# A decoder's second stage: attention scores in three bfloat16 products, and each batch's inputs made inside the loop

**Profile.** How to read it: one execution, slowest core, us unless ns; L and a number is a source line. 1 busy time by engine, 2 the same in 40 slices (tenths; PEclk the granted TensorE clock), 3 DMA queues, 4 the chain that set the end, 5 groups by cost and what they waited for, 6 DMA issues and landing times. The chain is left out here.

```text
span 2617.9 us, 45448 instructions
## 1 busy us (share of the span) xinstructions
PE 2136.7 (82%) x17118; PEld 1353.6 (52%) x17118; DVE 1705.1 (65%) x3355; ACT 1187.5 (45%) x2200; POOL 859.2 (33%) x649
## 2 busy tenths in 40 slices
PE   5996689797749996787789889887787897887777
PEld 3554147575449995344335444444555544555544
DVE  5875965466876765566667777746777534777653
ACT  2123855354533331432245555555665534556452
POOL 2110013134026663011257677563221223222041
PEclk8997789899769998798889999998989999989999
DMA  4111014343072113214313223102000001000000
GB/s 143 48 48 48 1 51 147 125 129 113 1 280 92 50 49 106 69 61 119 96 50 103 59 74 92 27 26 83 1 1 1 25 1 51 1 1 1 30 12 25
DMA packets 107464, 159.61 MB, mean 61 GB/s; under 512 B 26064, under 2 KB 85236, under 8 KB 104180
## 3 DMA queue, kind: packets, MB, share of 16 engines
q1 hardware_dynamic: 102836, 144.64, 17.8%
q0 software_dynamic: 4416, 12.06, 1.6%
HBM read 109.42 MB, written 47.19 MB: 60 GB/s over the span
## 5 line engine op out<-in xcount | busy, mean ns | idle before, releaser
L2880 DVE TENSOR_REDUCE xa_max<-psum 128x1 f32<-128x1024 f32 (+1 forms) x256 | 246.4, 987 | 95.5 <-PE psum L2791 90.9
L2962 ACT ACTIVATE xa_work<-psum 128x1024 f32<-128x1024 f32 (+1 forms) x208 | 212.9, 1024 | 181.8 <-PE psum L2814 176.3
L3019 POOL TENSOR_TENSOR xa_ctx_f<-xa_ctx_f,xa_work 128x1024 f32<-128x1024 f32 x96 | 226.8, 2363 | 42.5 <-ACT xa_work L2962 35.1
L3196 PE MATMUL psum<-xa_c_parts,x_hl_f 128*128 128x512 bf16 x576 | 152.0, 412 | 61.5 <-ACT qk_raw_l L3404 24.6
L993 POOL TENSOR_TENSOR text_q<-text_q 128x512 bf16<-128x512 f32 x64 | 81.1, 1281 | 346.1 <-ACT text_q L1363 192.7
L2791 PE MATMUL psum<-xa_key_rows,xa_query_rows 96*128 96x512 bf16 (+1 forms) x512 | 132.3, 350 | 30.5 <-DVE xa_max L2880 15.5
L2831 PE MATMUL psum<-xa_work,xa_values 128*32 128x128 f32 (+1 forms) x3328 | 141.1, 287 | 0.0
L2814 PE MATMUL psum<-xa_query_rows,xa_key_rows 98*128 98x512 bf16 (+1 forms) x416 | 130.4, 396 | 11.2 <-DVE xa_max L2880 11.2
L1701 PE MATMUL psum<-moe_rows,moe_w 128*128 128x256 bf16 x1104 | 130.1, 275 | 4.9 <-issue 4.9
L1960 ACT CAST x_ch<-moe_raw 128x512 bf16<-128x512 f32 x92 | 56.9, 618 | 158.8 <-DVE moe_raw L1875 158.2
L3196 PEld LDWEIGHTS psum<-xa_c_parts,x_hl_f 128*128 128x128 bf16 x576 | 55.9, 103 | 134.4 <-ACT qk_raw_l L3404 27.6
(11 more groups left out here) (479 smaller groups left out, 5068.6 us busy)
## 6 DMA issues: line engine op xcount, KB each, us to landing
text_q<-in_moe_w SPq DMA_DIRECT2D x64, 256.0 KB, 3.8
experts<-text_q SPq DMA_DIRECT2D x64, 256.0 KB, 3.0
moe_w<-experts SPq DMA_DIRECT2D x16, 1024.0 KB, 10.1
xa_key_rows<-cross_keys SPq DMA_DIRECT2D x48, 200.1 KB, 3.5
ctx_chunk<-in_ctxT SPq DMA_DIRECT2D x24, 300.0 KB, 3.1
cross_keys<-xa_k_hl SPq DMA_DIRECT2D x6, 800.5 KB, 3.7
moe_w<-pairs_out SPq DMA_DIRECT2D x8, 512.0 KB, 6.7
xa_ctx_f<-in_ctxT SPq DMA_DIRECT2D x4, 800.5 KB, 4.9
```

Source lines behind the costliest of these rows:

```text
L2880: v.tensor_reduce(t["maxes"][n % 2][:, qt * HU + a, part:part + 1], u.wide[:, 0:c1 - c0], AX.X, ALU.max).then_inc(*u.free)
L2962: act.activation(t["exps"][k % EXPS][0:rows], u.wide[0:rows].rearrange("p (m q) -> p m q", q=T), ACT.Exp, scale=1.0 / float(np.sqrt(np.flo ...
L3019: g.tensor_tensor(total, other, exps, ALU.add).then_inc(*s.added.up())
L3196: ins = pe.matmul(b.ap, x[:, i, h, w * P:(w + 1) * P], t["wqkv"][:, j, h, cols], start=(h, n) == (0, 0), stop=(h, n) == (1, 2))
```

**Starting point.**

| | us |
|---|---|
| median of 3 runs | 2617.85 (2617.51 to 2622.99) |
| the profiled execution, time | 2619.23 |
| its span | 2617.9 |
| TensorE busy over the span | 2136.7 (82%) |
| VectorE busy | 1705.1 (65%) |
| ScalarE busy | 1187.5 (45%) |
| GpSimd busy | 859.2 (33%) |

**Task.**

```python
def bitnet_linear(x, W, b):
    w_scale = jnp.maximum(jnp.mean(jnp.abs(W)), 1e-05)
    qW = jnp.sign(W) * (jnp.abs(W) > 0.5 * w_scale).astype(W.dtype)
    i_scale = jnp.maximum(jnp.max(jnp.abs(x)), 1e-08) / 127.0
    qx = jnp.clip(jnp.round(x / i_scale), -128.0, 127.0)
    out = jnp.einsum('...i,oi->...o', qx, qW) * (w_scale * i_scale)
    return out + b
...
vis = bitnet_linear(dinov2_features, W_d2v, b_d2v)
image_embeds = bitnet_linear(vis, W_img, b_img)
fused = bitnet_linear(text_embeddings, W_txt, b_txt)
inv_sqrt_e = 1.0 / math.sqrt(e)
for Wa, ba in ((W_att0, b_att0), (W_att1, b_att1)):
    kv = bitnet_linear(image_embeds, Wa, ba)
    k = jnp.concatenate([kv, kv], axis=-1)
    scores = jnp.einsum('bse,bpe->bsp', fused, k) * inv_sqrt_e
    attn = jax.nn.softmax(scores, axis=-1)
    fused = fused + 0.1 * jnp.einsum('bsp,bpe->bse', attn, k)
```

**Patch.**

- Scores: query sum and keys are split into a high and a low bfloat16 part, and each chunk of up to 512 columns takes three bfloat16 products (high-high, low-high, high-low) in place of one in float32. The output scale moves from the keys to the queries, the key bias is divided by it.
- The high part of a key chunk is written by ScalarE, then the low part by VectorE; both read the same PSUM bank. The query sum is made by GpSimd for each batch, its high part by ScalarE, its low part by VectorE.
- Both layers are one plan of 32 items, with no barrier between them. A round is a batch of a layer. Keys and values of round 0 come ahead; those of rounds 1 to 7 stand between a preceding item's scores and its product, in the first three items of rounds 0 to 4; rounds 3 and 4 each prepare two.
- The two bfloat16 parts of the keys take the room of the float32 keys; the last weights' steps move to other items.

```diff
-def attention_plan(layer):
-
-    plan = [("score", layer, 0, 0), ("score", layer, 0, 1), ("exp", layer, 0)]
-    for n in range(ITEMS):
-        more = n + 1 < ITEMS
-        plan += [("turn", layer, n, 0), ("turn", layer, n, 1), ("copy", layer, n, 0), ("copy", layer, n, 1)]
-        plan += [("expert", 2 * (ITEMS * layer + n))]
-        plan += [("score", layer, n + 1, 0)] if more else []
-        plan += [("later", layer, n - 1)] if n else []
-        plan += [("turn", layer, n, 2), ("turn", layer, n, 3), ("copy", layer, n, 2), ("copy", layer, n, 3)]
-        plan += [("score", layer, n + 1, 1), ("exp", layer, n + 1)] if more else []
-        plan += [("product", layer, n), ("expert", 2 * (ITEMS * layer + n) + 1)]
-        if layer and n in (3, 5, 7, 9, 11, 13):
-            plan += [("weights", (n - 3) // 2)]
-    return plan + [("later", layer, ITEMS - 1)]
+def prepared_round(r):
+
+    layer, b = divmod(r, B)
+    keys = [("keys", layer, 4 * b + n) for n in range(4)]
+    values = [("values", layer, b, g) for g in range(0, KT, 4)]
+    return [("asked", r)] + keys + values
+
+
+def attention_plan():
+
+    ahead = {0: [1], 1: [2], 2: [3], 3: [4, 5], 4: [6, 7]}
+    first = prepared_round(0)
+    plan = first[:5] + [("score", 0, 0), ("score", 0, 1), ("exp", 0)] + first[5:]
+    for i in range(2 * ITEMS):
+        r, place = divmod(i, TPB)
+        more = i + 1 < 2 * ITEMS
+        side = [step for other in ahead.get(r, []) for step in prepared_round(other)]
+        side = side[place * len(side) // 3:(place + 1) * len(side) // 3] if place < 3 else []
+        plan += [("turn", i, 0), ("turn", i, 1), ("copy", i, 0), ("copy", i, 1)] + [("expert", 2 * i)]
+        plan += [("score", i + 1, 0)] if more else []
+        plan += [("later", i - 1)] if i else []
+        plan += [("turn", i, 2), ("turn", i, 3), ("copy", i, 2), ("copy", i, 3)]
+        plan += [("score", i + 1, 1), ("exp", i + 1)] if more else []
+        plan += side
+        plan += [("product", i), ("expert", 2 * i + 1)]
+        if i - ITEMS in LARGE_AT:
+            plan += [("weights", LARGE_AT.index(i - ITEMS))]
+    return plan + [("later", 2 * ITEMS - 1)]
...
             t.update(wide=big[:, 0:HALVES * KEYS].rearrange("p (h s) -> p h s", h=HALVES), qx=qx,
-                     keys=big[:, 0:KEYS], values=big[:, KEYS:KEYS + B * KT * P].rearrange("p (b t d) -> p b t d", b=B, t=KT))
+                     keys=big[:, 0:KEYS].bitcast(BF16).rearrange("p (b x s) -> p b x s", b=B, x=2), values=big[:, KEYS:KEYS + B * KT * P].rearrange("p (b t d) -> p b t d", b=B, t=KT))
             spare = qx[:].rearrange("p h t -> p (h t)")
...
-            t["qsum"] = in_ctx("query_sum", [P, NTOK])
+            t["qsum"], t["q_f"] = in_ctx("query_sum", [P, 2, NTOK], BF16), in_ctx("query_f32", [P, T])
+            t["unscale"], t["key_bias"] = in_ctx("unscale", [P, 2]), in_ctx("key_bias", [P, 2])
...
-            for layer in range(2):
-                with ExitStack() as actx:
-                    mine = lambda name, shape: sb(name + "_bn%d" % layer, shape, F32, actx)
-                    t["probs"] = [mine("probs%d" % n, [P, S2]) for n in range(2)]
-                    t["turned"] = [mine("probs_t%d" % n, [P, KT, P]) for n in range(2)]
-                    for n, name in enumerate(("maxes", "nmax", "sums", "rsums")):
-                        t[name] = mine("softmax%d" % n, [P, ITEMS, 2])
-                    if layer:
-                        bitnet_weights_sp(m, s, t, use)
-                    expert_parts_sp(m, s, t, use, layer)
-                    expert_parts_pool(m, s, t, layer)
-                    bitnet_attention_pe(m, s, t, use, layer, plans[layer])
-                    bitnet_attention_dve(m, s, t, use, layer, plans[layer])
-                    bitnet_attention_act(m, s, t, use, layer, plans[layer])
-                    settle(m, [use["later", layer, ITEMS - 1].done, use["turn", layer, ITEMS - 1, 2].done, s.e0_stored.now(), s.e1_stored.now()])
+            t["probs"] = [in_ctx("probs%d" % n, [P, S2]) for n in range(2)]
+            t["turned"] = [in_ctx("probs_t%d" % n, [P, KT, P]) for n in range(2)]
+            for n, name in enumerate(("maxes", "nmax", "sums", "rsums")):
+                t[name] = in_ctx("softmax%d" % n, [P, 2 * ITEMS, 2])
+            expert_parts_sp(m, s, t, use)
+            bitnet_attention_pool(m, s, t, use, plan)
+            bitnet_attention_pe(m, s, t, use, plan)
+            bitnet_attention_dve(m, s, t, use, plan)
+            bitnet_attention_act(m, s, t, use, plan)
+            settle(m, [use["later", 2 * ITEMS - 1].done, use["turn", 2 * ITEMS - 1, 2].done, s.e0_stored.now(), s.e1_stored.now()])
...
+        if i == 2 * (ITEMS + LARGE_AT[0] - 3):
+            bitnet_weights_sp(m, s, t, use)
...
+def bitnet_attention_pool(m, s, t, use, plan):
+    g = m.nc.gpsimd
+    for step in plan:
+        if step[0] == "asked":
+            r, = step[1:]
+            layer, b = divmod(r, B)
+            q = slice(b * T, (b + 1) * T)
+            if layer:
+                g.wait_ge(*use["later", TPB * b + TPB - 1].done)
+            else:
+                for o in range(HALVES):
+                    g.wait_ge(*use["text", b, o].done)
+            if r:
+                g.wait_ge(*s.q_low(r))
+            g.tensor_tensor(t["q_f"][:], t["fused"][:, 0, q], t["fused"][:, 1, q], ALU.add).then_inc(*s.q_summed.up())
...
-    wq = t["q_att%d" % layer]
-    for c, (c0, c1) in enumerate(CHUNKS):
-        u = use["keys", layer, c]
-        pe.wait_ge(*s.quantized(32 + 2 * c + 2))
-        pe.wait_ge(*u.empty)
-        for h in range(HALVES):
-            ins = pe.matmul(u.ap[:, 0:c1 - c0], wq[:, h, :], t["q8"][:, h, c0:c1], start=h == 0, stop=h == 1)
-        ins.then_inc(*u.fill)
-    for b in range(B):
-        for g in range(0, KT, 4):
-            u = use["values", layer, b, g]
+    for step in plan:
+        kind = step[0]
+        if kind == "keys":
+            layer, c = step[1:]
+            u, (c0, c1) = use[step], CHUNKS[c]
+            pe.wait_ge(*s.quantized(32 + 2 * c + 2))
+            pe.wait_ge(*u.empty)
+            for h in range(HALVES):
+                ins = pe.matmul(u.ap[:, 0:c1 - c0], t["q_att%d" % layer][:, h, :], t["q8"][:, h, c0:c1], start=h == 0, stop=h == 1)
+            ins.then_inc(*u.fill)
+        elif kind == "values":
+            layer, b, g = step[1:]
+            u = use[step]
+            pe.wait_ge(*s.quantized(32 + 8 * b + 8))
             pe.wait_ge(*u.empty)
             for kt in range(g, min(g + 4, KT)):
                 rows = P if kt < KT - 1 else KLAST
                 a = b * S2 + kt * P
                 for h in range(HALVES):
-                    ins = pe.matmul(u.ap[0:rows, (kt - g) * P:(kt - g + 1) * P], t["q8"][:, h, a:a + rows], wq[:, h, :],
+                    ins = pe.matmul(u.ap[0:rows, (kt - g) * P:(kt - g + 1) * P], t["q8"][:, h, a:a + rows], t["q_att%d" % layer][:, h, :],
                                     start=(h == 0), stop=(h == 1))
             ins.then_inc(*u.fill)
-    pe.wait_ge(*s.q_summed(layer + 1))
-    pe.wait_ge(*use["keys", layer, len(CHUNKS) - 1].done)
-    pe.wait_ge(*use["values", layer, B - 1, 12].done)
-    for step in plan:
-        kind = step[0]
-        if kind == "score":
-            n, part = step[2:]
+        elif kind == "score":
+            i, part = step[1:]
+            layer, n = divmod(i, ITEMS)
             b, u = n // TPB, use[step]
             a, e = PARTS[part]
+            if n % TPB == 0 and part == 0:
+                pe.wait_ge(*s.q_low(i // TPB + 1))
+                pe.wait_ge(*use["keys", layer, 4 * b + 3].done)
             pe.wait_ge(*u.empty)
             for c0 in range(a, e, BANK):
                 c1 = min(c0 + BANK, e)
-                ins = pe.matmul(u.wide[:, c0 - a:c1 - a], t["qsum"][:, n * P:(n + 1) * P], t["keys"][:, b * S2 + c0:b * S2 + c1],
-                                start=True, stop=True)
+                for k, (x, w) in enumerate(PASSES):
+                    ins = pe.matmul(u.wide[:, c0 - a:c1 - a], t["qsum"][:, x, n * P:(n + 1) * P], t["keys"][:, b, w, c0:c1],
+                                    start=k == 0, stop=k == 2)
...
+            if n % TPB == 0:
+                pe.wait_ge(*use["values", layer, n // TPB, 12].done)
...
+    v.reciprocal(t["unscale"][:], t["s_out"][:, 2:4]).then_inc(*s.v_step.up())
+    v.wait_ge(*s.v_step.now())
+    for layer in range(2):
+        v.tensor_tensor(t["key_bias"][:, layer:layer + 1], t["unscale"][:, layer:layer + 1], m.col("b_att%d" % layer),
+                        ALU.mult).then_inc(*s.k_biased.up())
+    v.wait_ge(*s.k_biased(2))
     v.wait_ge(*s.quantized.now())
     v.wait_ge(*s.averaged.now())
-    for b in range(B):
-        for g in range(0, KT, 4):
-            u = use["values", layer, b, g]
+    last_weights = ternary_dve(m, s, t, use, LARGE, 1)
+    for step in plan:
+        kind = step[0]
+        if kind == "asked":
+            r, = step[1:]
```

(114 more changed lines are left out.)

57 lines of the change are left out of this document (30 added, 27 removed).

**Outcome.** The kernel needs nearly the same time, 0.49% less.

| | before | after |
|---|---|---|
| median of 8 runs, us | 2619.76 | 2606.97 |
| lowest to highest | 2615.32 to 2626.35 | 2601.74 to 2615.2 |
| span of the profiled execution | 2617.9 | 2613.9 |
| TensorE busy | 2136.7 | 2102.7 |
| VectorE busy | 1705.1 | 1726.8 |

The ratio is 0.9951, with a 95% interval of 0.9937 to 0.9966: the kernel is 0.5% faster, 12.8 us by the medians. The profiled execution after is the longest of its eight (2615.2 us, median 2607), and its rounding ends at 344.6 us against 340.4 before, ahead of everything that was changed. So stretches are compared here within one profile.

A forecast was written before the change was run, and what follows sets the result against it. The matmul engine was taken to set the pace, busy 40.00 of 40 us. Terms of -21 + 4 - 13 - 33 + 22 + 23 gave -18 us; since stalls lean high, 22 us less was forecast: 2596 us, range 2576 to 2612.

The forecast's parts named there:

- the charge for preparing two batches in one round: In the loop's two rounds that prepare two batches at once: 8 us of stall each, beside 3.2 us of matmuls a batch.
- first preparation: Between the end of rounding and the first scores: scores begin near 344 instead of 357 us, 13 us less.
- 22 us of matmuls: Inside the loop: key and value matmuls of seven batches now stand there, some 3.2 us a batch, 22 us added.
- 23 us of stalls: In the loop: held key banks stall six items about 1 us each and two double-batch rounds 8 us each.
- An item's scores take 0.65 us less: Score parts of each item: 1.89 and 1.20 us become about 1.45 and 1.0, 21 us less over 32 items.
- VectorE takes 4 us of it back over the loop: In the loop: the vector engine, already in step with the score parts, gives back some 4 us of their gain.
- the second 33 with barrier, drain and refill: Between the layers: 25 us of preparation, the wait for stores and the loop's drain and refill go, about 33 us.
- A single batch costs 3.2 us of matmuls and some 2 us of waits: Preparation in the loop: some 3.2 us of matmuls a batch, and about 1 us of stall per item with keys.
- A doubled round stalls by 8 us: In each of two rounds preparing two batches: keys hold banks until read behind both exponentials, 8 us of stall.
- The stall terms: Waits in the loop for held key banks: 23 us in all, called the softest terms and said to lean high.

**Why the direction and the range held, and the size did not.**

The forecast was 2596 us in a range of 2576 to 2612, with faster at 0.90. The kernel went from 2619.8 to 2607.0 us (ratio 0.9951, 0.9937 to 0.9966). The gain was 12.8 us where 22 were forecast: the step that failed is the charge for preparing two batches in one round, 29 us forecast and 37.6 found, beside a stretch that was put at nothing and cost 8.7.

The main cause of the outcome: the cheaper scores bring the gain. An item of 128 queries without preparation takes 6.55 us in place of 7.24. With one float32 product put back for each three (over the same bytes and with all splits kept, so that its scores are not the reference's) the kernel took 2624.8 us, 18 us more and 7 us slower than before the change. What the moved preparation saved outside the loop it cost inside it. With the second layer's inputs prepared in one stretch between the layers again, still without a barrier, the kernel took 2602.2 us, no more than the changed one; with the first layer's inputs made ahead of its loop it took 2609.5 us, the same again. The share that the doubling has in this was shown by giving each round one batch: 2594.1 us, 13 us less (that version also split the last weights' load and issued part of it later; about 6 us of its profile are left for that). No run puts the three products into the old plan, so what they give alone is not measured.

The sum by two profiles, from the end of rounding to the last item's exponential (292.1 us before, 283.1 after), in time between first exponentials:

| | forecast | found |
|---|---|---|
| scores, 31 intervals from 7.24 to 6.55 us | -17 | -21.4 |
| first preparation (23.9 to 9.7 us), first item | -13 | -15.9 |
| between the layers: 41.02 + 8.54 - 2 x 7.24 | -33 | -35.1 |
| three batches prepared one to a round | +16 | +17.1 |
| four batches prepared two to a round | +29 | +37.6 |
| last eleven intervals, with the last weights: 16.0 us over the undisturbed pace, 7.3 before | 0 | +8.7 |
| sum | -18 | -9.0 |

(The forecast's 22 us of matmuls and 23 us of stalls are split here by batches, 3.2 us of matmuls each. A batch is the keys and values of 512 queries; a round is the four items of such a batch.)

- *An item's scores take 0.65 us less, and VectorE takes 4 us of it back over the loop.* The first half held: the parts of 1.89 and 1.20 us became some 1.46 (an estimate, since one of six products has no record) and 0.91, some 0.7 us less, and the undisturbed interval fell by 0.69. What is given back was put too low. Against the same plan with float32 scores only 10.8 of 31 x 0.69 = 21.4 us came through between first and last exponential, by one profile each: 2.0 of 2.8 us in a round with one batch, and nothing in the last eleven intervals (88.1 us against 87.8).
- *The first preparation gives 13 us, the second 33 with barrier, drain and refill.* Right in size, 14.2 and 35.1.
- *A single batch costs 3.2 us of matmuls and some 2 us of waits.* 5.7 us measured, with two waits for a bank of keys of 1.4 and 0.5 us. In the stretch of single rounds TensorE was idle 3 us of 40 at the full clock.
- *A doubled round stalls by 8 us.* Its price was the mis-sized term: 29 us were forecast for the two rounds, 37.6 measured. The mechanism of the stall was named rightly, and its size nearly: keys keep PSUM banks until ScalarE is past both exponentials, and TensorE was idle for 4.09 and 2.97 us, 7.1 in a round. What the sum left out is what follows: behind the first wait TensorE's granted clock was 0.59 and the product took 5.00 us, behind the second it took 4.80, where 3.14 is usual; that is 3.5 us in a round. With one batch to a round the same stretch ran at a granted clock of 1.00. With keys' and values' steps moved behind the product in these rounds the items of 14.99 and 14.17 us fell to 11.50 and 10.40 (in the other such round the first fell only from 14.41 to 13.09), but the one between rose from 9.55 to 12.96, since now a finished product held its bank, and the kernel's time did not change (2604.9 us).
- *The stall terms lean high, so 4 us were taken off the sum.* The wrong way: they were low.
- The stretch of the last weights was put at nothing. Before, their 3 MB were issued at the end of the preparation between the layers; afterwards they are issued in the loop at 545.79 us, a piece of expert weights behind them was there 7.6 us after its issue, ScalarE waited 5.70 us and TensorE 4.64, and the item took 11.97 us. But the place of the load is not shown to be all of the 8.7 us: with float32 scores it stood at the same place, and the last eleven intervals were 8.2 us over that version's own pace of 7.24, about as before the change. So a good part of the term can be cheaper scores that do not come through beside this work. Which part is which stays open.
- The rest of the difference is the profile itself: it shows 9 us, the medians of eight runs 12.8. What the other 4 us are stays open; the profiled execution after was itself 8 us over its median.

The Trainium skill ("Perfetto Trace Analysis", on the optimization strategy) says that a gap which keeps coming back on the engine that should be full can mean too little PSUM for the next tile. The trace agrees: 19.7 us of idle TensorE, in ten waits, are all ended by the release of a bank of keys.

**What to carry to other kernels.**

Work moved into a loop is free only as far as its buffers come free in time: ask for each new step which shared bank it holds, which queue stands ahead of its release, and what stands behind it in TensorE's order. Spread such steps evenly, since two batches to a round cost over 9 us each and one costs 5.7. Ask too where a cheaper step still sets the pace: it saved 0.69 us in an undisturbed item and nothing in the stretch with the last weights. A load that used to be issued beside a removed phase has to find another place; look for what waits behind it in the same queue.

**What the runs showed of the hardware that was not expected.**

- A stall has an echo in the clock. After 4.80 us with TensorE busy for 0.71 of them its granted clock was 0.59 over the next 5.00 us, and 26 float32 matmuls took 5.00 us where 3.14 is usual. The same matmuls took 4.80 us after an idle of 2.97 us and 5.15 us after a wait that a DMA had begun. In the version with keys and values behind the product, eight transposes took 1.94 us for 1.04 after an idle of 2.56 us, at a granted clock of 0.50.
- Three bfloat16 products of a chunk are well under one float32 product: some 1.46 (estimated from the weight loads) against 1.89 us for 1024 columns, 0.91 against 1.20 for 577, though they are twelve matmuls an item for eight.
- A group of matmuls can look shorter than it is: the first score part showed five products of 1.25 us behind six weight loads, in all items but the first.
- A query sum on GpSimd that is not in the arithmetic of the main chain can still set its pace: put behind another GpSimd step, it held up four banks of keys, and ScalarE waited 2.54 us for it.
